# A product of two tiles in the scan of a Mamba-2 layer, written as an operation of three operands

## The diff under test

The product of `E` and `G` in `score` is issued as `(E mult 1.0) mult G` with the scalar 1.0 as an immediate. Tiles, order and waits stay as they are.

```diff
@@ -1081,10 +1081,11 @@
                         e.wait_ge(s_ex, 8 * (c + 1) + j + 1)
                         if c == -1 and j == 0:
                             e.wait_ge(p_gv, 1)
-                        e.tensor_tensor(bass.AP(b, o, [[1024, 128], [128, 4], [1, 128]]),
-                                        bass.AP(b, o, [[1024, 128], [128, 4], [1, 128]]),
-                                        bass.AP(G, (c + 1) * Q, [[NCH * Q, 128], [0, 4], [1, 128]]),
-                                        ALU.mult).then_inc(s_eg, 1)
+                        e.scalar_tensor_tensor(
+                            bass.AP(b, o, [[1024, 128], [128, 4], [1, 128]]),
+                            bass.AP(b, o, [[1024, 128], [128, 4], [1, 128]]), 1.0,
+                            bass.AP(G, (c + 1) * Q, [[NCH * Q, 128], [0, 4], [1, 128]]),
+                            ALU.mult, ALU.mult).then_inc(s_eg, 1)
```

## The computation

```python
def step(h, inputs):                       # the recurrence of the mixer
    dA_t, dt_t, B_t, x_t, C_t = inputs
    dBx = jnp.einsum('bh,bn,bhp->bhpn', dt_t, B_t, x_t)
    h = h * dA_t[:, :, None, None] + dBx
    y = jnp.einsum('bhpn,bn->bhp', h, C_t)
    return (h, y)
...
y = rmsnorm((ys + D * x) * silu(z), ssm_norm_w);  mixer = y @ out_proj_w.T
...
h = residual + mixer;  h = h + (silu(hn @ gate.T) * (hn @ up.T)) @ down.T     # hn = rmsnorm(h)
out = x + h + (silu(xn @ wg.T) * (xn @ wu.T)) @ wd.T                          # xn = layernorm(x)
```

## Baseline

| | |
|---|---|
| time, median of 3 runs | 2065.85 us |
| time of the profiled execution | 2064.65 us |
| its span on the slowest core (core 5) | 2063.0 us |
| busy over the span: TensorE, VectorE | 1731.8 us (84%), 897.2 us (43%) |
| busy over the span: ScalarE, GpSimd | 619.7 us (30%), 491.7 us (24%) |
| the score products, L1084: count, busy | 128, 119.5 us |
| idle time of VectorE just before them | 50.0 us |

### One profiled run, no edit

The page is one execution under the profiler, slowest core; times in us unless marked ns, Lnnn a source line. Parts: engine busy times, 40 slices in busy tenths (PEclk is TensorE's granted clock), DMA queues, the critical chain, the costliest instruction groups (busy, mean ns, idle before and its releaser), DMA issues. The chain is left out here.

```text
span 2063.0 us, 25484 instructions; the slowest of 8 cores (2049.0 to 2063.0 us)
## 1 busy us (share of the span) xinstructions
PE 1731.8 (84%) x9528; PEld 831.6 (40%) x9528; DVE 897.2 (43%) x975; ACT 619.7 (30%) x801; POOL 491.7 (24%) x260
## 2 busy tenths in 40 slices
PE   1568888982992588888829979999999999999999
PEld 0324555430441244444414434444444444444443
DVE  3599765796206578878703433111111222221111
ACT  1433674641322555555503322111000111111000
POOL 6610572349504333433320222000000000000000
PEclk9988999996996589999969989999999999999999
DMA  9412230211122522222196767621622822211222
GB/s 180 134 41 82 83 123 32 41 23 18 67 77 71 156 96 93 73 85 75 69 204 168 197 168 171 100 41 48 188 102 92 153 41 41 41 16 29 102 102 102
DMA packets 93432, 192.24 MB, mean 93 GB/s; under 512 B 19280, under 2 KB 49104, under 8 KB 92048
## 3 DMA queue, kind: packets, MB, share of 16 engines
q1 hardware_dynamic: 45008, 145.25, 20.9%
q0 software_dynamic: 46640, 45.16, 15.0%
q10 hardware_dynamic: 1664, 0.20, 0.1%
HBM read 185.01 MB, written 50.73 MB: 114 GB/s over the span
## 5 line engine op out<-in xcount | busy, mean ns | idle before, releaser
L1449 PE MATMUL P<-F_x,F_w 128*128 128x512 bf16 (+1 forms) x2944 | 643.4, 381 | 38.2 <-DMA F_w<-w_u 38.2
L1449 PEld LDWEIGHTS P<-F_x,F_w 128*128 128x128 bf16 (+1 forms) x2944 | 289.2, 99 | 385.1 <-issue 45.8
L1540 DVE TENSOR_TENSOR F_h<-F_h,P 128x512 bf16<-128x512 bf16 (+1 forms) x184 | 126.5, 688 | 513.1 <-PE P L1449 479.0
L1501 ACT ACTIVATE F_h<-P 128x512 bf16<-128x512 f32 (+1 forms) x184 | 109.8, 596 | 671.3 <-PE P L1449 671.3
L1469 PE MATMUL P<-F_wd,F_h 128*128 128x512 bf16 x1024 | 226.4, 379 | 0.0
L1547 DVE SCALAR_TENSOR_TENSOR F_io<-P,F_io 128x1024 f32<-128x1024 f32 x32 | 39.2, 1225 | 282.9 <-PE P L1469 282.9
L1469 PEld LDWEIGHTS P<-F_wd,F_h 128*128 128x128 bf16 x1024 | 98.9, 98 | 123.8 <-issue 6.8
L444 PE MATMUL P<-Wx,u_own 128*128 128x512 bf16 x512 | 112.5, 383 | 41.0 <-POOL Wx L276 41.0
L1084 DVE TENSOR_TENSOR s_E<-s_E,s_G 128x512 bf16<-128x512 bf16 x128 | 119.5, 950 | 50.0 <-ACT s_E L1204 49.9
L958 PE MATMUL P<-wout,s_ynT 128*128 128x512 bf16 x512 | 129.1, 382 | 10.3 <-DVE s_xn L1108 8.2
L1306 POOL DMA_DIRECT2D F_w<-w_g x11 | 9.8, 892 | 535.2 <-PE P L1449 370.9
(11 more groups left out here) (177 smaller groups left out, 1907.8 us busy)
## 6 DMA issues: line engine op xcount, KB each, us to landing
stg<-x_own SPq DMA_DIRECT2D x32, 512.0 KB, 4.0
F_io<-s_dram SPq DMA_DIRECT2D x32, 512.0 KB, 3.9
F_w<-w_g POOLq DMA_DIRECT2D x10, 1024.0 KB, 12.7
F_w<-w_u POOLq DMA_DIRECT2D x10, 1024.0 KB, 18.5
stg<-x_pre SPq DMA_DIRECT2D x16, 512.0 KB, 4.0
Wx<-w_in POOLq DMA_DIRECT2D x8, 1024.0 KB, 17.3
sz_dram<-zst SPq DMA_DIRECT2D x32, 256.0 KB, 2.0
s_sz<-sz_dram SPq DMA_DIRECT2D x16, 512.0 KB, 3.2
```

The source lines that it names most:

```text
L1449: mm = e.matmul(pr[0:kw, ts(j, 512)], w[:, o:o + kw], xs, start=(dc == 0), stop=(dc == NDC - 1))
L1501: e.activation(Hh[0:kw, o:o + 512], pairs[u % 3][0:kw, 0:512], AF.Silu, scale=SCL if n == 0 else 1.0).then_inc(f_si, 1)
L1540: e.tensor_tensor(Hh[0:kw, o:o + 512], Hh[0:kw, o:o + 512], pairs[u % 3][0:kw, 512:1024], ALU.mult).then_inc(f_rel, 1)
```

## Forecast, written ahead of the run

VectorE's order was taken to set the scan's pace from scores 4 and 5 to the state product's scaling; 4 x 0.27 = 1.1 us a chunk, times 16, adds 17 us: 2083 us, 2062 to 2103 us 8 times in 10.

## Measured

Change in run time: +0.66%.

The kernel after takes 2081.45 us, the median of six runs; two of them, and two of the six of the kernel before, were in a slower state in which the cores of a die have a lower granted clock (0.82 to 0.89 in the two of after, 0.945 or more on the other die), and every ratio here goes by the other runs alone. Those took 2079.7 to 2081.9 us after and 2064.91 to 2069.45 us before. The ratio is 1.0066, 95% interval 1.0049 to 1.0084: slower by about 0.7%, some 13.6 us (0.0066 of 2065.85 us). In the two profiled executions the spans of the eight cores are longer by 16.0 us on average (16589.9 less 16461.7 us in sum, over eight).

A forecast was written before the change was run, and what follows sets the result against it.

The forecast's parts named there:

- The cost of one operation: Score product in the scan: three-operand form estimated at 0.7 us for 512 columns, 0.27 us more than the plain product.
- fixed part: In the estimate for the three-operand score product: about 0.2 us taken as fixed, beside the convolution's 1275 ns for 1024 columns.
- No escape from GpSimd: Score products in the scan: the new form was expected to wait for GpSimd as before and work longer afterwards.
- the way out: Scores 4 and 5 don't wait for GpSimd, ending some 1.6 us earlier; about 17 us gained, 2049 us; faster 0.15.
- Half of the growth is free: Scan chunk: score 0 and scores 1 and 2 grow into waits; only scores 4 to 7 count, 1.1 us a chunk.
- VectorE's own chain: Scan from 849.02: VectorE runs without a gap from scores 4 and 5 to the state product's scaling; each score adds 0.27 us.
- The size: Whole scan: 4 x 0.27 = 1.1 us a chunk, times 16 is 17 us, giving 2083 us.

## Looking back

### Why the prediction was right

The main cause of the measured outcome: the three-operand form takes 694 ns for 128x512 bf16 where the plain product takes 426 ns. The plain product took as long, 0.69 us undisturbed and 21.31 us a chunk, in the kernel that read G in steps of two; so an operand more is not needed for a loss of this size, and why the form takes 0.27 us more no run shows. VectorE makes eight of these products, scores 0 to 7, in each chunk of 128 tokens. Four of them lie where VectorE sets the pace, and that makes a chunk 21.32 us in place of 20.25. The last of the 16 chunks makes no scores for a next one; over the other 15 it is 16 us. The spans of the cores grew by 16.0 us on average, 15.7 of them between the first gate of the second chunk and that of the last, and the measured ratio of 1.0066 (1.0049 to 1.0084) stands for 13.6 us on the slowest core.

- **The cost of one operation.** It was forecast at 0.7 us, 0.27 us more, from the convolution's row of the same form: 1275 ns for 1024 columns, with a fixed part put at 0.2 us. It measured 694 ns and 0.268 us more. Reading the price of an operation from another line of the same kernel, same form and same types, came within 0.01 us, in part by luck: the forecast named no row for the fixed part of 0.2 us, and with it the sum gives 0.74 us and not 0.7. The nearest rows of before are two instructions of the form with only 16 columns (L574 and L576, 128x16 f32), which take 175 and 169 ns, so that the fixed part there is below 0.18 us. The two rows of the form, 694 and 1279 ns, leave about 0.11 us by an estimate that takes the columns of both lines to cost the same.
- **No escape from GpSimd.** The forecast held that the new form, which reads two tensors from SBUF as the old one does, waits for GpSimd like it; the way out, a form that doesn't wait, would by its estimate have made the kernel some 17 us faster. It waits: the longest product is 2385 ns, against 2118, 267 ns more, as much as an undisturbed one grew. So both forms wait: 2118 ns at the longest and 426 undisturbed for the plain product, 2385 and 694 for the other. That it is the two tensors read from SBUF that make them wait was the author's estimate; every kernel read both, so no run tested it.
- **Half of the growth is free.** The forecast counted scores 4 to 7 only. With scores 0 to 3 alone in the new form the kernel kept its time (ratio 0.9993, 20.25 us a chunk); with scores 4 to 7 alone it lost all (1.0085, 21.31 us a chunk). The growth of the first ones goes into waits that were there already: for TensorE (score 0; 0.95 us shrinks to 0.68 us), for an exponential (scores 1 and 2; 0.80 us shrinks to 0.26 us) and for GpSimd (score 3). The forecast named the first two; the third it didn't name.
- **How score 4 counts.** The forecast put its 0.27 us on VectorE's own chain. The sum was right, the way was another, and for this term that is luck: score 4 runs between two GpSimd products and holds back the second, which the next score waits for. With score 4 alone in the new form GpSimd's two products took 4.21 us in place of 3.94, and the chunk 20.51 us.
- **The size.** Forecast 1.1 us a chunk and 17 us in all, for 16 chunks; measured 1.07 us a chunk in 15 of them, and 13.6 us for the whole (10.1 to 17.4 us by the interval). The rest of the kernel only shifts: of the 16.0 us by which the spans grew, 0.3 us lie outside the stretch from the second chunk to the last.

### What to carry to other kernels

An operation with one more operand is not free merely because that operand is a constant (here 694 ns against 426): look for a row of the same form in the profile, and compare its time per column with that of the operation it replaces. Then go through the stage's rows and ask of each instance which wait follows it; here eight instances a chunk grew by about 0.27 us each and four of them cost nothing. An instance that waits for another engine can still cost its growth, when it runs between two of that engine's instructions and puts off the second (score 4 alone: 20.51 us a chunk in place of 20.25).

### What the runs showed of the hardware that was not expected

Some chunks of the scan are 1.0 us longer still: of the third to thirteenth chunk of the eight cores, 5 of 88 with the change in full, 7 of 88 with scores 4 to 7 alone, 3 of 88 with G read in steps of two; none of 88 before, none with scores 0 to 3 or with score 4 alone. In each of them the granted clock of TensorE is 0.92 over the chunk, not 1.00. Windows of such a chunk after, core 7 (us, busy us and count of each engine, granted clock, DMA share, GB/s), and the wait from which TensorE starts again, with the same products in the chunk of the timeline above and before the change (core 5):

```profile
815.00:816.00 1.00, 0.64 (x3) 0.10 (x1) 1.00 (x2) 0.52 (x1) 0.00 (x0) 1.00 0.00 0
816.00:817.00 1.00, 0.45 (x2) 0.20 (x3) 1.00 (x3) 0.00 (x0) 0.00 (x0) 0.78 0.00 0
817.00:819.00 2.00, 2.00 (x6) 0.67 (x5) 2.00 (x3) 0.00 (x0) 0.00 (x0) 0.50 0.65 262
819.00:820.00 1.00, 1.00 (x4) 0.38 (x3) 1.00 (x2) 0.00 (x0) 0.00 (x0) 0.52 0.02 4
820.00:822.00 2.00, 2.00 (x37) 1.65 (x36) 0.36 (x1) 1.02 (x1) 0.00 (x0) 1.00 0.76 272
```

```profile
816.55 3.56 PE L958 MATMUL P<-wout,s_ynT 128*128 128x512 bf16 x8 [0.91 <-DVE s_xn L1109]
...
881.79 1.89 PE L958 MATMUL P<-wout,s_ynT 128*128 128x512 bf16 x8 [0.91 <-DVE s_xn L1109]
...
854.24 1.89 PE L958 MATMUL P<-wout,s_ynT 128*128 128x512 bf16 x8 [0.48 <-DVE s_xn L1108]
```

The clock falls to 0.50 just as TensorE's wait for VectorE's tail ends, and stays there for about 3 us. Eight products of the output projection take 3.56 us; in the chunk of the timeline above, with the same wait of 0.91 us and a clock of 1.00, they take 1.89 us. Before the change TensorE waited there too, for about 0.5 us, and kept its clock in all 88. With score 4 alone in the new form it waited 0.75 to 0.80 us and kept it in all 88 as well; in the three kernels that lost it the wait is 0.90 to 1.17 us. That the longer wait, which the change makes, is what lets the clock fall fits this, but was not tested by itself; 249 of the 264 chunks with the longer wait keep it. It comes to about one microsecond on a core that meets it once, some 0.6 us on average over the eight cores (five times in the profiled execution), a small part of the loss.
